# A three-way bf16 split before or after the one-hot mask, in the second edge pass of a two-layer graph network

## The chip, the cores and the metric

The kernel runs on one core of a Trainium2 chip. The metric is the device time of one execution in microseconds, and the median over several executions is what is compared. In the profile, PE is TensorE (PEld its weight loads), DVE is VectorE, ACT is ScalarE, POOL is GpSimd and SP is SyncE; a trailing q means the engine's sequencer.

## The reference, cut to what matters

Two message-passing layers over 50,000 nodes and 850,000 edges. The change touches only the second half of layer 1, in which each edge takes the row of its destination node from a table, multiplies it with a matrix computed from the edge's attributes, and is averaged into its source node:

```python
w = _edge_weights(edge_attr, fc1_w1, fc1_b1, fc1_w2, fc1_b2)   # relu MLP, 48 -> 48 -> 320
wa = w[:, :NS * NS].reshape(E, NS, NS)                          # NS = 16, NV = 4
wb = w[:, NS * NS:].reshape(E, NV, NS)
s = s0[dst]
v = v0[dst]
path_a = jnp.einsum('ei,eij->ej', s, wa)
path_b = jnp.einsum('eic,ec,eij->ej', v, sh1, wb) * float(1.0 / np.sqrt(3.0))
msg = (path_a + path_b) * float(1.0 / np.sqrt(NS + NV))
node1 = _seg_mean(msg, src, N)                                  # mean of the 16 numbers over the edges of a node
return _bn_scalar(node1, bn1_gs, bn1_bs)
```

## The kernel before, in words

The stages run one after another: laying out the edges, layer 0, the first edge pass of layer 1 (about 3,500 to 10,800 us of the profile), a sum over nodes, a batch norm that writes the table `s_tab`, and then the second edge pass, `back`, with which this case deals: 12,746 to 21,343 us, 40% of the span.

`back` goes over groups of 1,024 edges, 8 edges on each of 128 partitions (`TPG = 8`), 856 groups in all. Four input slots (`GPT = 4`) hold the edge rows `brow` and the gathered node rows `bxg`; products, hidden values, messages and one-hot matrices have two. For group g:

- SP loads the edge rows (`feed_back`). POOL issues 8 indirect gathers, one for each of the 8 edge columns (`gather`, L702, called in `back`): each reads 128 row numbers from `brow` and fetches 28 floats per partition from `s_tab` into `bxg`. Before columns 0, 2, 4 and 6 it waits for the product of group g - 2 of the same number (`R.prod`).
- PE turns the attributes (L1137), makes the hidden values (L1143) and the 320 weights of each edge, two columns at a time, into PSUM (`weights`, L1152, four steps k = 0 to 3). ACT copies and applies relu (L1411, L1417), and builds the one-hot matrix of each edge's position (`squares` L1423, `hot_nodes` L1430).
- DVE multiplies the weights in PSUM with the gathered rows (`multiply`, L1964, M0 to M3 below) and sums over the 20 inputs (`reduce_`, L1973, R0 to R3). It needs the group's gathers for `turn_vectors` (L1951) and `vectors` (L1956), which stand one group ahead, and adds the finished sums of group g - 2 into the output (`join` L2006, `add` L2016).

To add an edge's 16 numbers into its node exactly with bf16 matmuls, a message is split into three bf16 parts whose sum is the fp32 number. The upper half of each fp32 word is taken as its bf16 part (`bupper` is a view of the upper halves), and a subtraction leaves the rest. A node stands at one of 128 positions in one of four blocks; `blocks` (L1978, L1980) makes the mask of the edge's block, 8 x 4 numbers per partition, in PSUM beside the sums. `rest0` (L1985) and `rest1` (L1989) make the two rests on 8 x 16 numbers, and `spread` (L1996) multiplies all three parts with the mask: 8 x 4 x 48 bf16 numbers. PE's `nodes` (L1163) then multiplies the one-hot matrix with them, 8 matmuls of 192 columns.

All engines' orders are written out in the `body` functions. On DVE a group g runs: M0, rest0 of g - 1, M1, R0, rest1 of g - 1, M2, spread of g - 1, R1, join of g - 2, blocks, M3, R2, add, turn_vectors of g + 1, R3, add, vectors of g + 1. On PE: weights 0 and 1, hidden of g + 1, turning of g + 2, weights 2 and 3, nodes of g - 1.

Of the kernel before, what the change touches and what calls it, by code (L numbers as in the profile page):

```python
# [30 lines left out]
BF16 = mybir.dt.bfloat16  # L31
ALU = mybir.AluOpType
# [4 lines left out]
P = 128  # L37
TPG = 8
GPT = 4
EPT = 2 * GPT  # L40
EPG = P * TPG
# [3 lines left out]
NS, NV, SH = 16, 4, 3  # L45
H = 48
WN = NS * NS + NS * NV
NT = 5
L0 = 8 * NS
SLOT_AT, POS_AT, SH_AT, DST_AT, GATE_AT, S_AT, VEC_AT, ATTR_AT, ONE_AT, ROW = 0, 1, 2, 5, 6, 10, 26, 26, 38, 74  # L50
# [16 lines left out]
def build(nc, N, NG, x, src_cols, dst_cols, typ_cols, vec_cols, dst_row, attr, attr_rows, turn_no,  # L67
# [45 lines left out]
    with ExitStack() as ctx:  # L113
# [3 lines left out]
        def sem(name):  # L117
            return ctx.enter_context(nc.semaphore(name))
# [43 lines left out]
        fixed_sb, cnt8, tot, need, incl, begin, run0, older, gbin, zrow, spread = views  # L162
# [16 lines left out]
        def carve(sizes):  # L179
            views, at = [], 0  # L180
            for n in sizes:
                views.append(arena[:, at:at + n])
                at += n
            assert at <= ARENA, at
            return views
# [11 lines left out]
        c = sem("dve_step")  # L197
# [120 lines left out]
        for n in (EPT * EPG // 2, GPT * BHW // 2, 4 * SW):  # L318
# [26 lines left out]
        assert 4 * 4 * HROW <= NFIX + TPG * HB and S_AT + 3 * SW <= HROW  # L345


        v = carve([GPT * TPG * ROW, GPT * TPG * 32, 2 * 2 * WN, EPG, 2 * EPG // 2, 2 * TPG * 3 * NS,
                   2 * TPG * P // 2, TPG * P // 2, TPG * NV * SH, 8 * NS, 0, 2 * TPG * 4 * 3 * NS // 2, 4, TPG])
        brow = v[0].rearrange("p (s t c) -> p s t c", s=GPT, t=TPG)  # L350
        bxg = v[1].rearrange("p (s t c) -> p s t c", s=GPT, t=TPG)
        bprod = v[2].rearrange("p (s t w) -> p s t w", s=2, t=2)
        bhT = v[3].rearrange("p (s e) -> p s e", s=2)
        bea = v[4].rearrange("p (s e) -> p s e", s=2)
        bmsg = v[5].rearrange("p (s t q c) -> p s t q c", s=2, t=TPG, q=3)
        bupper = v[5].bitcast(BF16).rearrange("p (s t q c w) -> p s t q c w", s=2, t=TPG, q=3, w=2)[:, :, :, :, :, 1]
        bhot = v[6].bitcast(BF16).rearrange("p (s t n) -> p s t n", s=2, t=TPG)
        bsq = v[7].bitcast(BF16).rearrange("p (t n) -> p t n", t=TPG)
        bblk = pair[:, :, 24 * NS:24 * NS + TPG * 4].rearrange("p s (t m) -> p s t m", t=TPG)
        assert 24 * NS + TPG * 4 <= 512  # L360
        bspread = v[11].bitcast(BF16).rearrange("p (s t m w) -> p s t m w", s=2, t=TPG, m=4)
        four, blk = v[12], v[13]
        vtmp = v[8].rearrange("p (t j c) -> p t j c", j=NV, c=SH)
        bnew = v[9].rearrange("p (h w) -> p h w", h=2)
# [60 lines left out]
        class BackLoop:  # L425


            def __init__(r):
                r.ld = [sem(f"b_ld{s}") for s in range(GPT)]
                r.gathered = [sem(f"b_gathered{s}") for s in range(GPT)]  # L430
                r.turned = sem("b_turned")
                r.ea_copied = sem("b_ea_copied")
                r.hid = sem("b_hid")
                r.relu = sem("b_relu")
                r.weights = sem("b_weights")
                r.prod = sem("b_prod")
                r.red = sem("b_red")
                r.vec_terms = sem("b_vec_terms")
                r.squared = sem("b_squared")
                r.blk = sem("b_blk")  # L440
                r.blocks = sem("b_blocks")
                r.rested = sem("b_rested")
                r.vec = sem("b_vec")
                r.hot = sem("b_hot")
                r.rest = sem("b_rest")
                r.parted = sem("b_parted")
                r.summed = sem("b_summed")
                r.joined = sem("b_joined")
                r.added = sem("b_added")
# [474 lines left out]
        def _(pe):  # L924
# [203 lines left out]
            def back():  # L1128
# [27 lines left out]
                def nodes(g, s, first):  # L1156
                    pe.wait_ge(R.hot, g + 1)
                    pe.wait_ge(R.parted, g + 1)
                    if not first:
                        pe.wait_ge(R.joined, g - 1)  # L1160
                    for h in range(2):
                        for t in range(4):
                            last = pe.matmul(pair[:, s % 2, h * 12 * NS:(h + 1) * 12 * NS], bhot[:, s % 2, 4 * h + t, :],  # L1163
                                             bspread[:, s % 2, 4 * h + t].rearrange("p m w -> p (m w)"), start=t == 0, stop=t == 3)
                    last.then_inc(R.summed, 1)

                def body(it, first, last):
# [291 lines left out]
        def _(dve):  # L1459
# [482 lines left out]
            def back(into):  # L1942
# [15 lines left out]
                def multiply(g, s, k, first):  # L1958
                    dve.wait_ge(R.weights, 4 * g + k + 1)
                    if k == 0:  # L1960
                        dve.wait_ge(R.vec, g + 1)
                    if not (first and k < 2):
                        dve.wait_ge(R.red, 4 * g + k - 1)
                    tt(bprod[:, k % 2].rearrange("p t (j i) -> p t j i", i=I),  # L1964
                       wide[k % 2][:, :, 0:WN].rearrange("p t (j i) -> p t j i", i=I),
                       bxg[:, s, 2 * k:2 * k + 2, 12:12 + I].unsqueeze(2).broadcast_to([P, 2, J, I]),
                       ALU.mult).then_inc(R.prod, 1)

                def reduce_(g, s, k, first):
                    dve.wait_ge(R.prod, 4 * g + k + 1)  # L1970
                    if k == 0 and not first:
                        dve.wait_ge(R.parted, g - 1)
                    red(bmsg[:, s % 2, 2 * k:2 * k + 2, 0, :], bprod[:, k % 2].rearrange("p t (j i) -> p t j i", i=I),  # L1973
                        AX, ALU.add).then_inc(R.red, 1)

                def blocks(g, s, it):
# [3 lines left out]
                    tt(bblk[:, s % 2], blk.unsqueeze(2).broadcast_to([P, TPG, 4]),  # L1980
                       four.unsqueeze(1).broadcast_to([P, TPG, 4]), ALU.is_equal).then_inc(R.blocks, 1)

                def rest0(g, s):
                    dve.wait_ge(R.red, 4 * g + 4)
                    tt(bmsg[:, s % 2, :, 1, :], bmsg[:, s % 2, :, 0, :], bupper[:, s % 2, :, 0, :], ALU.subtract).then_inc(R.rest, 1)  # L1985

                def rest1(g, s):
                    dve.wait_ge(R.rest, g + 1)
                    tt(bmsg[:, s % 2, :, 2, :], bmsg[:, s % 2, :, 1, :], bupper[:, s % 2, :, 1, :], ALU.subtract).then_inc(R.rested, 1)  # L1989

                def spread(g, s, first):
                    dve.wait_ge(R.rested, g + 1)
                    dve.wait_ge(R.blocks, g + 1)
                    if not first:
                        dve.wait_ge(R.summed, g - 1)
                    tt(bspread[:, s % 2], bupper[:, s % 2].rearrange("p t q c -> p t (q c)").unsqueeze(2).broadcast_to([P, TPG, 4, 3 * NS]),  # L1996
                       bblk[:, s % 2].unsqueeze(3).broadcast_to([P, TPG, 4, 3 * NS]), ALU.mult).then_inc(R.parted, 1)

                def bins_of(g):
                    return [half_bin(2 * g + h, h) for h in range(2)]  # L2000
# [17 lines left out]
                def body(it, first, last):  # L2018
                    for s in range(GPT):
                        g = it * GPT + s  # L2020
                        f = first and s == 0
                        before, two = (s - 1) % GPT, (s - 2) % GPT
                        joins = not (first and s < 2)
                        more = not (last and s == GPT - 1)
                        multiply(g, s, 0, f)
                        if not f:
                            rest0(g - 1, before)
                        multiply(g, s, 1, f)
                        reduce_(g, s, 0, first and s < 2)
                        if not f:  # L2030
                            rest1(g - 1, before)
                        multiply(g, s, 2, f)
                        if not f:
                            spread(g - 1, before, first and s < 3)
                        reduce_(g, s, 1, False)
                        if joins:
                            at = bins_of(g - 2)
                            join(g - 2, two, first and s < 3)
                        blocks(g, s, it)
                        multiply(g, s, 3, f)  # L2040
                        reduce_(g, s, 2, False)
                        if joins:
                            add(g - 2, 0, at[0])
                        if more:
                            turn_vectors(g + 1, (s + 1) % GPT, it + (s + 1) // GPT)
                        reduce_(g, s, 3, False)
                        if joins:
                            add(g - 2, 1, at[1])
                        if more:
                            vectors(g + 1, (s + 1) % GPT)  # L2050
# [5 lines left out]
                    body(it, False, False)  # L2056
                body(last_turn, False, True)
                end = last_turn * GPT + (GPT - 1)
                rest0(end, GPT - 1)
                rest1(end, GPT - 1)  # L2060
                spread(end, GPT - 1, False)
                for g, s in ((end - 1, GPT - 2), (end, GPT - 1)):
                    at = bins_of(g)
                    join(g, s, False)
# [162 lines left out]
```

## Time and profile before

| | us |
|---|---|
| median of 3 runs | 21445.28 |
| lowest, highest | 21428.77, 21470.49 |
| the profiled execution's own time | 21428.77 |
| its span | 21426.9 |
| DVE busy, of the span | 18726.9 (87%) |
| POOL busy | 15260.3 (71%) |
| PE busy | 14864.9 (69%) |
| ACT busy | 11891.7 (55%) |

Busy shares are over the whole span and several stages; what a change in one stage is worth is read from a window inside that stage. An indirect DMA of POOL counts as busy while POOL makes it; the transfer itself is the DMA queues' time.

### The profile page before, as it was taken

To read this page: it belongs to the slowest core of one execution; us is meant where nothing else is said; L and a number is where in the kernel's file an instruction comes from. 1 tells how busy PE (TensorE), PEld (TensorE's weight loads), DVE (VectorE), ACT (ScalarE), POOL (GpSimd) and SP (SyncE) were. 2 spreads that over 40 slices of the span, in tenths; PEclk is the share of its full clock that TensorE was granted. 3 is DMA by queue.
4 is the path that set the end of the run, shared out by engine and by line. 5 is a ranking of instruction groups with operands and counts; after the bars stand their busy time and mean duration, and the time that the engine had idled before them with its cause. 6 is when DMAs were issued, how large, how long until landed. Compare 5 with 4: busy or idle time off the path is not lost. (4 is left out here: it accounts for less than half of the span.)

```text
span 21426.9 us, 431318 instructions
## 1 busy us (share of the span) xinstructions
PE 14864.9 (69%) x100949; PEld 8460.1 (39%) x100949; DVE 18726.9 (87%) x34632; ACT 11891.7 (55%) x25942; POOL 15260.3 (71%) x17363
## 2 busy tenths in 40 slices
PE   6555777777777777777666647777777777777775
PEld 2553333333443444444466633333333333333332
DVE  8338888889999989999888889999999999999999
ACT  1003444447888888888899954444444444444443
POOL 0775777777777777777777757777777777777776
PEclk6777888788888888888766667777777777777777
DMA  5223333333333333333222222222222222222222
GB/s 169 73 70 109 104 104 106 106 104 101 102 106 102 101 102 107 101 101 103 83 32 32 32 37 42 42 41 42 41 42 42 42 42 42 42 41 42 41 42 38
DMA packets 1980248, 1527.91 MB, mean 71 GB/s; under 512 B 1365171, under 2 KB 1761203, under 8 KB 1924053
## 3 DMA queue, kind: packets, MB, share of 16 engines
q1 hardware_dynamic: 1496774, 1074.38, 17.9%
q0 software_dynamic: 461632, 418.91, 9.4%
q10 hardware_dynamic: 21456, 31.22, 0.4%
q14 instruction: 356, 2.92, 0.0%
q8 instruction: 30, 0.49, 0.0%
HBM read 1174.25 MB, written 348.96 MB: 71 GB/s over the span
## 5 line engine op out<-in xcount | busy, mean ns | idle before, releaser
L795 POOL DMA_INDIRECT rows_d<-arena x6656 | 6514.1, 979 | 2478.3 <-issue 1922.4
L702 POOL DMA_INDIRECT arena<-s_tab,arena x6848 | 6489.7, 948 | 2241.2 <-issue 1826.6
L1052 PE MATMUL wide<-w,arena 64*128 64x320 f32 x13312 | 2862.0, 538 | 1709.7 <-DVE arena L1783 1698.3
L1152 PE MATMUL wide<-w,arena 64*128 64x320 f32 x13696 | 3579.0, 631 | 412.1 <-DVE arena L1964 354.7
L1417 ACT ACTIVATE arena<-duo,b 128x512 f32<-128x512 f32 x856 | 588.1, 687 | 4703.1 <-PE duo L1143 4691.7
L1964 DVE TENSOR_TENSOR arena<-wide,arena 128x640 f32<-128x640 f32 x3424 | 2811.3, 821 | 378.7 <-PE wide L1152 229.6
L1792 DVE TENSOR_REDUCE arena<-arena 128x40 f32<-128x640 f32 x3328 | 2691.2, 809 | 219.0 <-DMA rows_d<-arena 218.9
L1973 DVE TENSOR_REDUCE arena<-arena 128x32 f32<-128x640 f32 x3424 | 2770.9, 809 | 0.0
L1783 DVE TENSOR_TENSOR arena<-wide,arena 128x640 f32<-128x640 f32 x3328 | 2700.2, 819 | 64.6 <-PE wide L1052 28.3
L1052 PEld LDWEIGHTS wide<-w,arena 64*128 64x128 f32 x13312 | 1235.4, 213 | 2888.5 <-DVE arena L1783 2598.3
L1163 PE MATMUL pair<-arena 128*128 128x192 bf16 x6848 | 847.6, 276 | 2033.3 <-ACT arena L1430 1131.4
L1152 PEld LDWEIGHTS wide<-w,arena 64*128 64x128 f32 x13696 | 1462.8, 249 | 1735.0 <-DVE arena L1964 1372.6
L1423 ACT ACTIVATE arena<-ids,arena 128x128 bf16<-128x128 f16 x6848 | 2082.0, 389 | 0.1
L1305 ACT ACTIVATE arena<-bins,arena 128x98 bf16<-128x98 f32 x6656 | 1864.0, 362 | 0.0
L1163 PEld LDWEIGHTS pair<-arena 128*128 128x128 bf16 x6848 | 608.5, 107 | 2496.5 <-issue 1544.8
L1996 DVE TENSOR_TENSOR arena<-arena,pair 128x1536 bf16<-128x1536 bf16 x856 | 1491.7, 1743 | 0.0
L1918 DVE TENSOR_SCALAR T<-ids,arena 128x512 bf16<-128x512 f16 x3300 | 1241.6, 441 | 283.0 <-DMA arena<-rows_d 277.0
L1143 PE MATMUL duo<-arena,w 128*128 128x512 f32 x1712 | 1382.2, 899 | 0.7 <-ACT arena L1411 0.7
L1031 PE MATMUL duo<-arena,w 128*128 128x512 f32 x1664 | 1362.0, 912 | 0.0
L1386 ACT ACTIVATE T<-ids,arena 128x512 bf16<-128x512 f16 x1500 | 984.4, 713 | 170.3 <-DMA arena<-rows_d 138.1
L1019 PE MATMUL pair<-T,tri 128*128 128x490 bf16 x1664 | 551.5, 417 | 742.4 <-DVE T L1806 714.9
L1298 ACT ACTIVATE arena<-duo,b 128x512 f32<-128x512 f32 x832 | 566.4, 681 | 851.0 <-PE duo L1031 849.4
(257 smaller groups left out, 26031.3 us busy)
## 6 DMA issues: line engine op xcount, KB each, us to landing
arena<-rows_d SPq DMA_DIRECT2D x1712, 148.0 KB
arena<-in_attr SPq DMA_DIRECT2D x208, 1024.0 KB
T<-rel SPq DMA_DIRECT2D x208, 1024.0 KB
arena<-in_attr_rows SPq DMA_DIRECT2D x208, 768.0 KB
arena<-s_tab,arena POOLq DMA_INDIRECT x6848
rows_d<-arena POOLq DMA_INDIRECT x6656
arena<-rows_d SPq DMA_DIRECT2D x1200, 52.0 KB, 2.3
T<-rows_d SPq DMA_DIRECT2D x512, 52.0 KB
```

The lines of the kernel that those rows point to most:

```text
L702: pool.indirect_dma_start(out=dst_, out_offset=None, in_=tab, in_offset=bass.IndirectOffsetOnAxis(ap=idx, axis=0)).then_inc(signal, 16)
L795: pool.indirect_dma_start(out=rows_d, out_offset=bass.IndirectOffsetOnAxis(ap=ui[:, s % GPT, t:t + 1], axis=0), in_=M[:, s % GPT, t, :], i ...
L1052: last = pe.matmul(wide[k % 2][:, j, 0:WN], hT[half, s % 2, k * P:(k + 1) * P], w2_sb[0][half, :], start=True, stop=True)
L1152: last = pe.matmul(wide[k % 2][:, j, 0:WN], bhT[half, s % 2, k * P:(k + 1) * P], w2_sb[1][half, :], start=True, stop=True)
L1163: last = pe.matmul(pair[:, s % 2, h * 12 * NS:(h + 1) * 12 * NS], bhot[:, s % 2, 4 * h + t, :], bspread[:, s % 2, 4 * h + t].rearrange("p ...
L1305: last = act.activation(bin_sq[:, t * NB:(t + 1) * NB], bins98[:, 0:NB], ACT.Square, scale=-1.0, bias=sd[:, s, t:t + 1])
L1423: last = act.activation(bsq[:, t, :], ids512[:, 0:P], ACT.Square, scale=-1.0, bias=brow[:, s, t, POS_AT:POS_AT + 1])
L1783: tt(prod[:, k % 2].rearrange("p t (j i) -> p t j i", i=I), wide[k % 2][:, :, 0:WN].rearrange("p t (j i) -> p t j i", i=I), xg[:, s % GPT, ...
L1792: red(M[:, s % GPT, k:TPG:4, GATE_AT:GATE_AT + J], prod[:, k % 2].rearrange("p t (j i) -> p t j i", i=I), AX, ALU.add).then_inc(R.red, 1)
L1964: tt(bprod[:, k % 2].rearrange("p t (j i) -> p t j i", i=I), wide[k % 2][:, :, 0:WN].rearrange("p t (j i) -> p t j i", i=I), bxg[:, s, 2 * ...
L1973: red(bmsg[:, s % 2, 2 * k:2 * k + 2, 0, :], bprod[:, k % 2].rearrange("p t (j i) -> p t j i", i=I), AX, ALU.add).then_inc(R.red, 1)
L1996: tt(bspread[:, s % 2], bupper[:, s % 2].rearrange("p t q c -> p t (q c)").unsqueeze(2).broadcast_to([P, TPG, 4, 3 * NS]), bblk[:, s % 2]. ...
```

## The change

The order of masking and splitting is turned round. `masked` first multiplies the fp32 messages with the mask, 8 x 4 x 16 numbers, into part 0 of `bpart`; `rest0` and `rest1` then make the two rests from the masked numbers, so all three instructions go over 8 x 4 x 16 = 512 fp32 numbers. A number times 0 or 1 splits into the same parts as before or into zeros. The mask `bblk` moves from PSUM to the arena in SBUF. `nodes` reads the upper halves of `bpart` directly, with one 16-bit number in every 4 bytes, where it read packed bf16 before. The order on DVE becomes M0, masked, M1, R0, rest0, M2, R1, rest1, join.

```diff
-        v = carve([GPT * TPG * ROW, GPT * TPG * 32, 2 * 2 * WN, EPG, 2 * EPG // 2, 2 * TPG * 3 * NS,
-                   2 * TPG * P // 2, TPG * P // 2, TPG * NV * SH, 8 * NS, 0, 2 * TPG * 4 * 3 * NS // 2, 4, TPG])
+        v = carve([GPT * TPG * ROW, GPT * TPG * 32, 2 * 2 * WN, EPG, 2 * EPG // 2, 2 * TPG * NS,
+                   2 * TPG * P // 2, TPG * P // 2, TPG * NV * SH, 8 * NS, 2 * TPG * 4, 2 * TPG * 4 * 3 * NS, 4, TPG])
...
-        bblk = pair[:, :, 24 * NS:24 * NS + TPG * 4].rearrange("p s (t m) -> p s t m", t=TPG)
-        bspread = v[11].bitcast(BF16).rearrange("p (s t m w) -> p s t m w", s=2, t=TPG, m=4)
+        bblk = v[10].rearrange("p (s t m) -> p s t m", s=2, t=TPG)
+        bpart = v[11].rearrange("p (s t m q c) -> p s t m q c", s=2, t=TPG, m=4, q=3)
+        bupper = v[11].bitcast(BF16).rearrange("p (s t m q c w) -> p s t m q c w", s=2, t=TPG, m=4, q=3, w=2)[:, :, :, :, :, :, 1]
...
                             last = pe.matmul(pair[:, s % 2, h * 12 * NS:(h + 1) * 12 * NS], bhot[:, s % 2, 4 * h + t, :],
-                                             bspread[:, s % 2, 4 * h + t].rearrange("p m w -> p (m w)"), start=t == 0, stop=t == 3)
+                                             bupper[:, s % 2, 4 * h + t].rearrange("p m q c -> p (m q c)"), start=t == 0, stop=t == 3)
...
-                def rest0(g, s):
+                def masked(g, s, first):
                     dve.wait_ge(R.red, 4 * g + 4)
-                    tt(bmsg[:, s % 2, :, 1, :], bmsg[:, s % 2, :, 0, :], bupper[:, s % 2, :, 0, :], ALU.subtract).then_inc(R.rest, 1)
-
-                def rest1(g, s):
-                    dve.wait_ge(R.rest, g + 1)
-                    tt(bmsg[:, s % 2, :, 2, :], bmsg[:, s % 2, :, 1, :], bupper[:, s % 2, :, 1, :], ALU.subtract).then_inc(R.rested, 1)
-
-                def spread(g, s, first):
-                    dve.wait_ge(R.rested, g + 1)
                     dve.wait_ge(R.blocks, g + 1)
                     if not first:
                         dve.wait_ge(R.summed, g - 1)
-                    tt(bspread[:, s % 2], bupper[:, s % 2].rearrange("p t q c -> p t (q c)").unsqueeze(2).broadcast_to([P, TPG, 4, 3 * NS]),
-                       bblk[:, s % 2].unsqueeze(3).broadcast_to([P, TPG, 4, 3 * NS]), ALU.mult).then_inc(R.parted, 1)
+                    tt(bpart[:, s % 2, :, :, 0, :], bmsg[:, s % 2].unsqueeze(2).broadcast_to([P, TPG, 4, NS]),
+                       bblk[:, s % 2].unsqueeze(3).broadcast_to([P, TPG, 4, NS]), ALU.mult).then_inc(R.masked, 1)
+
+                def rest0(g, s):
+                    dve.wait_ge(R.masked, g + 1)
+                    tt(bpart[:, s % 2, :, :, 1, :], bpart[:, s % 2, :, :, 0, :], bupper[:, s % 2, :, :, 0, :], ALU.subtract).then_inc(R.rest, 1)
+
+                def rest1(g, s):
+                    dve.wait_ge(R.rest, g + 1)
+                    tt(bpart[:, s % 2, :, :, 2, :], bpart[:, s % 2, :, :, 1, :], bupper[:, s % 2, :, :, 1, :], ALU.subtract).then_inc(R.parted, 1)
```

DVE's instructions inside the loop of `back`, before (M0 to R1 of one group; `arena` and `wide` are the SBUF arena and the weights' PSUM, `pair` the PSUM of sums and mask, names in brackets are the semaphores waited for):

```order
L1964 TENSOR_TENSOR arena<-wide,arena 128x640 [waits b_red]
L1985 TENSOR_TENSOR arena<-arena 128x8x16 [waits b_red]
L1959 REGISTER_ALU
L1964 TENSOR_TENSOR arena<-wide,arena 128x640 [waits b_red,b_weights]
L1973 TENSOR_REDUCE arena<-arena 128x2x16 [waits b_parted,b_prod]
L1989 TENSOR_TENSOR arena<-arena 128x8x16 [waits b_rest]
L1959 REGISTER_ALU
L1964 TENSOR_TENSOR arena<-wide,arena 128x640 [waits b_red,b_weights]
L1996 TENSOR_TENSOR arena<-arena,pair 128x1536 [waits b_summed,b_blocks,b_rested]
L1973 TENSOR_REDUCE arena<-arena 128x2x16 [waits b_prod]
```

The same stretch on DVE with the change (line numbers from 1963 on are one lower or otherwise moved: L1963 is `multiply`, L1972 `reduce_`, L1987 `masked`, L1992 `rest0`, L1996 `rest1`):

```order
L1963 TENSOR_TENSOR arena<-wide,arena 128x640 [waits b_red]
L1987 TENSOR_TENSOR arena<-arena 128x32x16 [waits b_summed,b_blocks,b_red]
L1958 REGISTER_ALU
L1963 TENSOR_TENSOR arena<-wide,arena 128x640 [waits b_red,b_weights]
L1972 TENSOR_REDUCE arena<-arena 128x32 [waits b_masked,b_prod]
L1992 TENSOR_TENSOR arena<-arena 128x32x16 [waits b_masked]
L1958 REGISTER_ALU
L1963 TENSOR_TENSOR arena<-wide,arena 128x640 [waits b_red,b_weights]
L1972 TENSOR_REDUCE arena<-arena 128x32 [waits b_prod]
L1996 TENSOR_TENSOR arena<-arena 128x32x16 [waits b_rest]
```

The three instructions sit where the old rests sat, except that the last one now stands behind R1 and the long one before R1 is gone. No other engine's order changes.

## Rows read from the trace of the kernel before

**Rows 1.** The page's span, and busy time by engine.

```profile
span 21426.9 us, 431318 instructions
PE 14864.9 (69%) x100949; PEld 8460.1 (39%) x100949; DVE 18726.9 (87%) x34632; ACT 11891.7 (55%) x25942; POOL 15260.3 (71%) x17363
```

**Rows 2.** Busy time by engine in a stretch: stretch, length, engines, PE clock, DMA, GB/s.

```profile
14000.00:20000.00 6000.00, 4291.66 (x17942) 2093.45 (x17941) 5662.99 (x10769) 2712.56 (x6578) 4535.29 (x4787) 0.78 0.23 42
```

**Rows 3.** POOL's gathers, 14,000 to 20,000 us: durations; idle time before them (us, times).

```profile
L702 POOL DMA_INDIRECT arena<-s_tab,arena x4787: 938/944/1071, 13999.4 to 19999.3; - x200
...
  issue: 1275.7, 4181
  DVE arena L1964: 189.3, 606
```

**Rows 4.** The chain that ended last, 17,000 to 17,022 us: shares, and one piece.

```profile
by line: issue 48.9%; POOL arena L702 36.6%; DMA arena<-s_tab,arena 11.1%; DVE T L2016 0.9%; DVE arena L1973 0.8%; DVE arena L1956 0.8%; DVE arena L1964 0.5%; POOLq L902 0.4%; DVE arena L1951 0.4%; DVEq L1963 0.3%; DVEq L1955 0.2%; POOLq L9
...
17017.26 2.44 DMA arena<-s_tab,arena
```

**Rows 5.** DVE's groups, 14,000 to 20,000 us: busy us, mean ns | idle before.

```profile
L1996 DVE TENSOR_TENSOR arena<-arena,pair 128x1536 bf16<-128x1536 bf16 x598 | 1042.1, 1743 | 0.0
...
L1989 DVE TENSOR_TENSOR arena<-arena 128x128 f32<-128x128 f32 x598 | 172.8, 289 | 0.0
```

**Rows 6.** DVE in order of time: start us, duration us, what [idle before].

```profile
17009.90 0.24 DVE L1951 TENSOR_TENSOR arena<-arena 128x96 f32<-128x96 f32 x1
17010.06 0.80 DVE L1973 TENSOR_REDUCE arena<-arena 128x32 f32<-128x640 f32 x1
17010.79 0.21 DVE L2016 TENSOR_TENSOR T<-T,arena 128x64 f32 x1
...
17011.36 0.82 DVE L1964 TENSOR_TENSOR arena<-wide,arena 128x640 f32<-128x640 f32 x1 [0.19 <-DVE arena L1956]
17012.10 0.28 DVE L1985 TENSOR_TENSOR arena<-arena 128x128 f32<-128x128 f32 x1
17012.29 0.82 DVE L1964 TENSOR_TENSOR arena<-wide,arena 128x640 f32<-128x640 f32 x1
...
17014.69 1.74 DVE L1996 TENSOR_TENSOR arena<-arena,pair 128x1536 bf16<-128x1536 bf16 x1
17016.35 0.81 DVE L1973 TENSOR_REDUCE arena<-arena 128x32 f32<-128x640 f32 x1
...
17019.72 0.32 DVE L1951 TENSOR_TENSOR arena<-arena 128x96 f32<-128x96 f32 x1
```

**Rows 7.** POOL in order of time, the same stretch.

```profile
17017.26 0.94 POOL L702 DMA_INDIRECT arena<-s_tab,arena  x1 [0.30 <-issue]
17018.51 0.94 POOL L702 DMA_INDIRECT arena<-s_tab,arena  x1 [0.30 <-issue]
```

**Rows 8.** DVE and POOL in order of time, a stretch at 19,820 us.

```profile
19820.21 0.28 DVE L1989 TENSOR_TENSOR arena<-arena 128x128 f32<-128x128 f32 x1
19820.24 1.07 POOL L702 DMA_INDIRECT arena<-s_tab,arena  x1 [0.30 <-issue]
...
19821.15 1.74 DVE L1996 TENSOR_TENSOR arena<-arena,pair 128x1536 bf16<-128x1536 bf16 x1
...
19821.61 0.94 POOL L702 DMA_INDIRECT arena<-s_tab,arena  x1 [0.30 <-issue]
```

**Rows 9.** POOL, then DVE, in the first edge pass at 7,980 us.

```profile
7979.32 0.97 POOL L795 DMA_INDIRECT rows_d<-arena  x1 [0.30 <-issue]
7980.60 1.23 POOL L795 DMA_INDIRECT rows_d<-arena  x1 [0.31 <-issue]
...
7980.50 0.49 DVE L1774 TENSOR_SCALAR arena<-T,spare 128x1024 bf16<-128x1024 bf16 x1 [0.34 <-DVE arena L1792]
```

**Rows 10.** PE in order of time, behind the spread at 17,014.69 us.

```profile
17016.67 1.46 PE L1163 MATMUL pair<-arena 128*128 128x192 bf16 x8 [2.69 <-DVE arena L1996]
17018.06 2.22 PE L1152 MATMUL wide<-w,arena 64*128 64x320 f32 x8
```

More of the change, by code:

```diff
@@ L354, in build @@
         bea = v[4].rearrange("p (s e) -> p s e", s=2)
-        bmsg = v[5].rearrange("p (s t q c) -> p s t q c", s=2, t=TPG, q=3)
-        bupper = v[5].bitcast(BF16).rearrange("p (s t q c w) -> p s t q c w", s=2, t=TPG, q=3, w=2)[:, :, :, :, :, 1]
+        bmsg = v[5].rearrange("p (s t c) -> p s t c", s=2, t=TPG)
         bhot = v[6].bitcast(BF16).rearrange("p (s t n) -> p s t n", s=2, t=TPG)
         bsq = v[7].bitcast(BF16).rearrange("p (t n) -> p t n", t=TPG)
-        bblk = pair[:, :, 24 * NS:24 * NS + TPG * 4].rearrange("p s (t m) -> p s t m", t=TPG)
-        assert 24 * NS + TPG * 4 <= 512
-        bspread = v[11].bitcast(BF16).rearrange("p (s t m w) -> p s t m w", s=2, t=TPG, m=4)
+        bblk = v[10].rearrange("p (s t m) -> p s t m", s=2, t=TPG)
+        bpart = v[11].rearrange("p (s t m q c) -> p s t m q c", s=2, t=TPG, m=4, q=3)
+        bupper = v[11].bitcast(BF16).rearrange("p (s t m q c w) -> p s t m q c w", s=2, t=TPG, m=4, q=3, w=2)[:, :, :, :, :, :, 1]
         four, blk = v[12], v[13]
@@ L441, in __init__ @@
                 r.blocks = sem("b_blocks")
-                r.rested = sem("b_rested")
+                r.masked = sem("b_masked")
                 r.vec = sem("b_vec")
@@ L1971, in reduce_ @@
                     if k == 0 and not first:
-                        dve.wait_ge(R.parted, g - 1)
-                    red(bmsg[:, s % 2, 2 * k:2 * k + 2, 0, :], bprod[:, k % 2].rearrange("p t (j i) -> p t j i", i=I),
+                        dve.wait_ge(R.masked, g - 1)
+                    red(bmsg[:, s % 2, 2 * k:2 * k + 2, :], bprod[:, k % 2].rearrange("p t (j i) -> p t j i", i=I),
                         AX, ALU.add).then_inc(R.red, 1)
@@ L2026, in body @@
                         if not f:
-                            rest0(g - 1, before)
+                            masked(g - 1, before, first and s < 3)
                         multiply(g, s, 1, f)
@@ L2030, in body @@
                         if not f:
+                            rest0(g - 1, before)
+                        multiply(g, s, 2, f)
+                        reduce_(g, s, 1, False)
+                        if not f:
                             rest1(g - 1, before)
[L2032 to L2035, printed above, removed]
                         if joins:
@@ L2058, in back @@
                 end = last_turn * GPT + (GPT - 1)
+                masked(end, GPT - 1, False)
                 rest0(end, GPT - 1)
                 rest1(end, GPT - 1)
-                spread(end, GPT - 1, False)
                 for g, s in ((end - 1, GPT - 2), (end, GPT - 1)):
```

## The prediction

> **What bounds the kernel now.** I read the page first, then the window of the second edge pass, then POOL's gathers, the chain of waits, and last DVE and POOL side by side in order of time.
>
> The page points at DVE: 87% busy over the span against POOL's 71% [rows 1]. Inside the pass it looks stronger still: in 6,000 us DVE is busy 5663 and POOL 4535 [rows 2]. But the gathers tell otherwise. There are 4787 in that window, eight to a group, so 598.4 groups and 10.03 us per group. They take 4535.3 us, and the idle time before them is 1275.7 + 189.3 us [rows 3], together the whole 6,000. The reader is to see that this idle time isn't free: each gather stands 0.30 us behind the one before, 0.94 + 0.30 us, a step of 1.25 [rows 7]. The 606 gaps put down to a DVE multiply average 0.31 us, the same as the 4181 of "issue" (0.31): POOL passes that wait without stopping. Eight steps are 10.0 us, so of the 10.03 only some 0.03 isn't POOL's own pace. The chain agrees: in 22 us it is 85% POOL's issue and gathers and 11% the landing of one [rows 4]. DVE is nearly as full, yet it is POOL that sets the pace, and DVE waits for a landing now and then: at 17,019.72 its L1951 starts 2.46 us behind the gather issued at 17,017.26 [rows 4, 6, 7].
>
> **DVE's own cost.** By start to start, a 128-number instruction costs 0.19 to 0.20 us (17,012.10 to 17,012.29) and the spread of 1536 costs 1.66 (14.69 to 16.35) [rows 6]. The slope is (1.66 - 0.20) / 1408 = 1.04 ns a number, so 512 numbers cost 0.20 + 384 x 0.00104 = 0.60 us. Per group two rests and the spread go, 2 x 0.20 + 1.66 = 2.06; three of 0.60 come, 1.80. DVE saves 0.26 us a group, 856 x 0.26 = 223 us. The mask of 32 numbers goes to SBUF instead of PSUM; I put it at nothing, since neither is on POOL's path. The saving itself lies beside POOL's 10.0 us: it can take away at most the 0.03, 26 us.
>
> **What the new instructions do to the gathers.** In [rows 8], L1989, which has both inputs in SBUF, starts 0.03 us before a gather does; that gather takes 1.07 instead of 0.94, 0.13 longer, which is 128 numbers at 1.04 ns: the gather is held until DVE has streamed its numbers. 0.94 us later, the spread runs for 1.74 us with one input in SBUF and the mask in PSUM, and the gather that starts in the middle of it takes 0.94. So the longest instruction of the group costs POOL nothing, and the short ones do, if they stand across the start of a gather. That these rests are so short, 289 ns on average and 128 numbers [rows 5], is why the largest gather is 1071 ns and the median 944 [rows 3]. For a longer instruction the nearest row is in the first edge pass, where L1774, an instruction of another kind, starts 0.10 us before a scatter and makes it 1.23 instead of 0.97, 0.26 longer [rows 9].
>
> With the change masked, rest0 and rest1 each have both inputs in SBUF and stream for 512 x 1.04 = 0.53 us. Held gathers lengthen POOL's step directly. Two workings:
>
> By chance of phase: one instruction covers a gather's start with probability 0.53 / 1.25 and holds it half its length, 0.53 x 0.53 / (2 x 1.25) = 0.11 us. Three are 0.34 us; the two old rests gave 2 x 0.007. Net 0.33 us a group, 279 us.
>
> By a walk in time: if POOL is the bound, DVE waits at L1951 for the eighth gather in every group, and this ties the phases. Let L1951 start at 0, as at 17,019.72; the eighth gather was at -2.46, the next at -1.21, then 0.04, 1.29, 2.54. From [rows 6], M0 starts at 1.46 (17,009.90 to 17,011.36) and what follows it at 2.20. So masked streams from 2.20 to 2.73 and holds the gather of 2.54 for 0.19. The following ones stand at 3.98 and 5.23. M1 at 2.80, R0 at 3.54 (a multiply costs 0.74), rest0 at 4.27 (a reduce 0.73), until 4.80: no gather starts. M2 at 4.87, R1 at 5.61, rest1 at 6.34 until 6.87: it holds the gather of 6.48 for 0.39. The eighth is at 8.12, lands at 8.12 + 2.46 = 10.58, and that is the period; DVE would be there at 9.37 and waits. That is 0.55 us a group over 10.03, 471 us.
>
> The two differ by where three instructions happen to stand, and the landing that ties them scatters. I take the middle, 375 us or 0.44 us a group. The profiled execution took 21,428.8 us, 16.5 below the median of the runs shown, so the sum is 21,804 by its own time and 21,820 against the median. From both sides: without any hold the term is -26 us; with all three instructions standing at their worst across a gather it is 3 x 0.53 = 1.59 us a group, or 1,360 us, which the spacing excludes, since masked and rest0 lie 2.07 us apart, 0.82 modulo 1.25.
>
> The Trainium skill (SBUF — State Buffer, "Who interferes with whom") says that a DVE instruction with two SBUF inputs contends with a GpSimd instruction that reads SBUF, which the held gather in [rows 8] bears out. The same section says that a probe had not seen `tensor_tensor` stall DMA, and infers that descriptor generation needs only the write side. By that the sum would be -26 us, a rival below; [rows 8] speak against it.
>
> **The other edits.** `parted` comes with the end of rest1 at about 7.02 (6.34 + 0.68 of duration) where it came with that of the spread at 14.69 + 1.74 - 9.90 = 6.5. PE then needs 1.46 us for its eight matmuls and 2.22 for weights 0 and 1 of the next group [rows 10]: 8.5, and weights 0 by half of 2.22, 9.6, against the next M0 at 10.58 + 1.46 = 12.04. Reading every second 16-bit number isn't in these rows; from nothing to a doubling to 2.9 us, it stays under cover (11.05). The register loads for the join stood under the spread and now stand under R1 and rest1, 1.33 us; what would show there falls into DVE's wait of a microsecond. The waits of masked are for work of the group before and for sums two groups back, long done.
>
> **Rivals.**
> 1. Gathers aren't held by these instructions, or by no more than today. Then POOL's 10.0 us stays and the change is hidden: 21,445 - 26 to 21,445. For it: most gathers, even ones in the median, show no hold. Against it: [rows 8]. Chance 0.11.
> 2. Faster: the gaps put down to DVE's multiply are true waits, and POOL could go at (4535 + 1276) / 598.4 = 9.71 us a group, below DVE's 9.77 (10.03 - 0.26). It decides if 189.3 us of such gaps vanish as DVE gets faster. Then the whole 223 us comes through: 21,222. Against: 0.31 us before every gather whoever released it. Chance 0.04.
> 3. PE is late: the spaced operand makes the eight matmuls longer than 12.04 - 7.02 - 1.11 = 3.9 us. At 4.4 us, three times today's, M0 is 0.5 us late, which makes some 400 us on top of nothing else if holds are absent: 21,850. Chance 0.04.
> 4. The phases fall worse than in my walk, two holds near their full 0.53: from 0.65 us a group on, over 22,000. Chance 0.07.
>
> **How the numbers follow.** The forecast, held gathers between 0.18 and 0.65 us a group, has 0.74: 21,600 to 22,000, and 21,820 in it. The range is these bounds; outside are rivals 1, 2 and 4, 0.22, less the upper part of the first that a small hold would give. A measurement of this kernel can tell about 0.2%, 43 us, from no change. Slower: 0.74 + 0.04 + 0.07 = 0.85; same: rival 1, 0.11; faster: rival 2, 0.04.
>
> **What would show it.** The gathers' number stays and their mean rises from 947 ns (4535.29 / 4787) to about 1000 (0.44 / 8 = 55 ns more), with a maximum near 1.47 us, and the long ones start inside L1987, L1992 or L1996 of the new kernel and never inside multiplies or reduces. The 0.30 us gaps stay. DVE's busy share in the pass falls from 94% to about 88%, with its new idle time before the instruction that was L1951, released by the gathers' DMA, in nearly every group. The three new instructions take about 0.68 us each. I am wrong if the gathers stay at 944 to 950 ns, if the period falls under 10.0 us, or if DVE's idle time stands before the multiplies, released by PE.

## The result, and the profile after

The changed kernel takes 22,008.96 us (median of 4 runs, 22,000.34 to 22,013.42) against 21,444.0 for the kernel before: 1.026 times as long, 95% interval 1.0246 to 1.0273. It is slower by 565 us, as the sign of the forecast had it, but 189 us above the 21,820 forecast and 9 us above the range.

The page's busy line, the window of the pass, POOL's gathers, DVE's groups in that window, and a landing in the chain of waits, of the kernel after (columns as in [rows 1 to 5]; all line numbers are one lower or moved, L701 is the gather, L1987, L1992 and L1996 are masked, rest0 and rest1, L1950 is `turn_vectors`):

```profile
PE 14649.8 (67%) x100949; PEld 8462.0 (38%) x100949; DVE 18535.4 (84%) x34632; ACT 11892.1 (54%) x25942; POOL 15844.2 (72%) x17363
...
14000.00:20000.00 6000.00, 3886.67 (x16826) 1964.39 (x16826) 5184.02 (x10096) 2543.12 (x6166) 4632.68 (x4487) 0.81 0.22 39
...
L701 POOL DMA_INDIRECT arena<-s_tab,arena x4487: 940/944/1458, 14000.3 to 19999.4; - x196
...
  issue: 1239.0, 4066
  DVE arena L1963: 128.3, 421
...
L1996 DVE TENSOR_TENSOR arena<-arena 128x512 f32<-128x512 f32 x561 | 381.7, 680 | 0.0
...
L1950 DVE TENSOR_TENSOR arena<-arena 128x96 f32<-128x96 f32 x561 | 146.4, 261 | 698.3 <-DMA arena<-s_tab,arena 698.2
...
17012.98 2.62 DMA arena<-s_tab,arena
```

The same 6,000 us now hold 4487 gathers where they held 4787 [rows 2, 3], so a group takes 10.70 us instead of 10.03: 0.67 x 856 = 574 us, which covers the whole loss of 565. DVE works less, 18,535 us against 18,727 [rows 1], and waits more: 698 us before L1950, for the gathered rows, in a window that knew such a wait only now and then. POOL's busy time rose by 584 us over the span (15,260.3 to 15,844.2) with the same number of instructions. The median gather is still 944 ns; the mean is 1032 (4632.68 / 4487), the longest 1458. So a few gathers in each group have become long. What a gather takes beyond its own 0.94 us is called its hold below.

One group in order of time, DVE first and then POOL (start us, duration us, what, idle before it):

```profile
17004.84 0.26 DVE L1950 TENSOR_TENSOR arena<-arena 128x96 f32<-128x96 f32 x1 [1.35 <-DMA arena<-s_tab,arena]
...
17007.06 0.68 DVE L1987 TENSOR_TENSOR arena<-arena 128x512 f32<-128x512 f32 x1
...
17009.11 0.68 DVE L1992 TENSOR_TENSOR arena<-arena 128x512 f32<-128x512 f32 x1
...
17011.17 0.68 DVE L1996 TENSOR_TENSOR arena<-arena 128x512 f32<-128x512 f32 x1
...
17015.61 0.26 DVE L1950 TENSOR_TENSOR arena<-arena 128x96 f32<-128x96 f32 x1 [1.25 <-DMA arena<-s_tab,arena]
...
17007.16 1.40 POOL L701 DMA_INDIRECT arena<-s_tab,arena  x1 [0.30 <-issue]
17008.87 0.95 POOL L701 DMA_INDIRECT arena<-s_tab,arena  x1 [0.30 <-issue]
17010.12 0.94 POOL L701 DMA_INDIRECT arena<-s_tab,arena  x1 [0.30 <-issue]
17011.36 1.31 POOL L701 DMA_INDIRECT arena<-s_tab,arena  x1 [0.30 <-issue]
17012.98 0.94 POOL L701 DMA_INDIRECT arena<-s_tab,arena  x1 [0.31 <-issue]
```

masked starts at 17,007.06, a gather 0.10 later: it takes 1.40 us instead of 0.94. rest1 starts at 17,011.17, a gather 0.19 later: 1.31. rest0 stands between two gathers and costs nothing in this group. These are the two holds of the prediction's walk, masked 0.46 long here and rest1 0.37, where the walk had 0.19 and 0.39. Over all groups of the pass, masked's holds average 0.34 us a group and rest1's 0.36.

### The profile page after: what moved, and what is told of

Read it like the earlier page. It is cut to its first block and busy times, and to the rows that moved or that the text cites. A ratio compares the mean times of both kernels' runs of the same rounds, so it can differ in the third digit from the quotient of the medians.

```text
span 22008.2 us, 431318 instructions
## 1 busy us (share of the span) xinstructions
PE 14649.8 (67%) x100949; PEld 8462.0 (38%) x100949; DVE 18535.4 (84%) x34632; ACT 11892.1 (54%) x25942; POOL 15844.2 (72%) x17363
## 5 line engine op out<-in xcount | busy, mean ns | idle before, releaser
L701 POOL DMA_INDIRECT arena<-s_tab,arena x6848 | 7071.4, 1033 | 2233.3 <-issue 1892.1
L1051 PE MATMUL wide<-w,arena 64*128 64x320 f32 x13312 | 2862.0, 538 | 1727.2 <-DVE arena L1782 1716.0
L1151 PE MATMUL wide<-w,arena 64*128 64x320 f32 x13696 | 3345.1, 599 | 966.1 <-DVE arena L1963 959.6
L1963 DVE TENSOR_TENSOR arena<-wide,arena 128x640 f32<-128x640 f32 x3424 | 2809.4, 821 | 149.9 <-DVE arena L1955 121.5
L1972 DVE TENSOR_REDUCE arena<-arena 128x32 f32<-128x640 f32 x3424 | 2769.2, 809 | 0.0
L1162 PE MATMUL pair<-arena 128*128 128x192 bf16 x6848 | 1021.1, 311 | 2274.4 <-DVE arena L1996 1083.0
L1162 PEld LDWEIGHTS pair<-arena 128*128 128x128 bf16 x6848 | 718.8, 118 | 2744.3 <-issue 2299.0
L1030 PE MATMUL duo<-arena,w 128*128 128x512 f32 x1664 | 1363.9, 914 | 0.0
L1142 PE MATMUL duo<-arena,w 128*128 128x512 f32 x1712 | 1311.5, 857 | 0.7 <-ACT arena L1410 0.7
L1950 DVE TENSOR_TENSOR arena<-arena 128x96 f32<-128x96 f32 x856 | 223.4, 261 | 1090.5 <-DMA arena<-s_tab,arena 1090.2
```

What stands on the lines that cost most here:

```text
L701: pool.indirect_dma_start(out=dst_, out_offset=None, in_=tab, in_offset=bass.IndirectOffsetOnAxis(ap=idx, axis=0)).then_inc(signal, 16)
L1030: pe.matmul(banks[0][:, :], w1_sb[0][:, :], ea[:, s, :], start=True, stop=True).then_inc(R.hid, 1)
L1051: last = pe.matmul(wide[k % 2][:, j, 0:WN], hT[half, s % 2, k * P:(k + 1) * P], w2_sb[0][half, :], start=True, stop=True)
L1151: last = pe.matmul(wide[k % 2][:, j, 0:WN], bhT[half, s % 2, k * P:(k + 1) * P], w2_sb[1][half, :], start=True, stop=True)
L1963: tt(bprod[:, k % 2].rearrange("p t (j i) -> p t j i", i=I), wide[k % 2][:, :, 0:WN].rearrange("p t (j i) -> p t j i", i=I), bxg[:, s, 2 * ...
L1972: red(bmsg[:, s % 2, 2 * k:2 * k + 2, :], bprod[:, k % 2].rearrange("p t (j i) -> p t j i", i=I), AX, ALU.add).then_inc(R.red, 1)
```

## Experiments

Each is the changed kernel with one edit, but for spread_sbuf, which is the kernel before with one edit. Each was timed beside the kernel before on one chip. The kernel before itself read 21,431.5 to 21,463.5 us in these sets, so a difference between kernels of different sets is good to some 30 us.

**One input in PSUM.** The same instructions, but none of the three has two SBUF inputs. The rests subtract the mask, so the split is left out.

```diff
-        bblk = v[10].rearrange("p (s t m) -> p s t m", s=2, t=TPG)
+        bblk = pair[:, :, 24 * NS:24 * NS + TPG * 4].rearrange("p s (t m) -> p s t m", t=TPG)
...
-                    tt(bpart[:, s % 2, :, :, 1, :], bpart[:, s % 2, :, :, 0, :], bupper[:, s % 2, :, :, 0, :], ALU.subtract)
+                    tt(bpart[:, s % 2, :, :, 1, :], bpart[:, s % 2, :, :, 0, :], bblk[:, s % 2].unsqueeze(3).broadcast_to([P, TPG, 4, NS]), ALU.subtract)
...                                                  (rest1 likewise)
```

> The changed kernel with the same three instructions of 512 numbers, but each with one input in SBUF and one in PSUM: the mask goes back to PSUM, and rest0 and rest1 subtract the mask (in PSUM) instead of the upper halves, which leaves the split out (wrong rests, same sizes). Theory, gathers held by DVE instructions with two SBUF inputs: no long gathers are left, mean back to about 945 ns, period 10.0 us a group, 21,400 to 21,450 us. Rival 1, the loss comes from the new order, from DVE's instructions as such or from the spaced operand of the matmuls: all of these are unchanged, so it stays near 22,009 us. Rival 2, only part is the hold: in between, 21,600 to 21,900.

21,414.24 us, ratio 0.9991 to the kernel before (0.9981 to 1.0). POOL's gathers and the last of the three instructions, same window:

```profile
L701 POOL DMA_INDIRECT arena<-s_tab,arena x4797: 940/944/1032, 14000.0 to 19999.1; - x200
...
L1996 DVE TENSOR_TENSOR arena<-arena,pair 128x512 f32<-128x512 f32 x600 | 406.3, 677 | 0.0
...
L1950 DVE TENSOR_TENSOR arena<-arena 128x96 f32<-128x96 f32 x599 | 157.8, 263 | 337.4 <-DMA arena<-s_tab,arena 337.0
```

The instruction takes 677 ns where it took 680, DVE's order and the spaced operand of the matmuls are those of the changed kernel, and the whole loss is gone, with 595 us less than the changed kernel: in the window no gather is over 1032 ns. In the changed kernel 797 of the 818 gathers that start within 0.53 us behind masked's start are held by more than 0.1 us; here it is none of 784. So the cause is where the second input lies. It also settles what the saving on DVE is worth: the period is 10.01 us, 0.02 less than before, and the interval reaches up to no change.

**The mask alone back in PSUM.** The first line of the edit above, without the others.

> The changed kernel with the mask back in PSUM, so masked has one SBUF input and the two rests still have two. Theory with tied phases: masked's hold of 0.4 us a group goes, and with it rest1 moves against the gathers; if the eighth gather lands 2.6 us after its start, as in the changed kernel, rest1 falls between two gathers and the period is 10.0 (21,430 us), if 2.45, rest1 holds one for 0.4 (10.5, 21,850 us); in any case the answer isn't simply the sum less masked's own share (10.3, 21,680). Theory with phases by chance: two instructions x 0.11 us, 10.2, 21,620 us. Rival, no hold: 22,009 us.

21,607.54 us (1.0082; 1.0065 to 1.0098). The window has 10.23 us a group, and no gather is held by masked:

```profile
L701 POOL DMA_INDIRECT arena<-s_tab,arena x4694: 940/944/1467, 13999.6 to 19999.9; - x196
```

Over the pass 403 of the 6848 gathers are longer than 1.22 us, all but a few at the start of rest1: it holds one in somewhat under half the groups and misses in the others. That is neither answer of the walk alone, but both by turns, and by the walk's own condition: behind a landing of up to 2.5 us, 391 of 436 groups have one long gather; behind a longer landing, 4 of 373. The average comes near the estimate by chance, which is no proof of that way of working.

**The spread with two SBUF inputs.** The kernel before, with the mask moved to SBUF as the change does, and nothing else.

```diff
-                   2 * TPG * P // 2, TPG * P // 2, TPG * NV * SH, 8 * NS, 0, 2 * TPG * 4 * 3 * NS // 2, 4, TPG])
+                   2 * TPG * P // 2, TPG * P // 2, TPG * NV * SH, 8 * NS, 2 * TPG * 4, 2 * TPG * 4 * 3 * NS // 2, 4, TPG])
...
-        bblk = pair[:, :, 24 * NS:24 * NS + TPG * 4].rearrange("p s (t m) -> p s t m", t=TPG)
+        bblk = v[10].rearrange("p (s t m) -> p s t m", s=2, t=TPG)
```

> The kernel before with one thing changed, the mask in SBUF instead of PSUM, so that the spread of 1536 numbers has two SBUF inputs. It streams for 1.6 us, longer than POOL's step, so it holds a gather in every group. Theory with tied phases: it starts 4.8 us behind the gathered rows' first reader, where a gather stands at 4.9 to 5.05, so the hold is 1.35 to 1.5 us, period 11.3 to 11.5, 22,550 to 22,700 us, with gathers up to 2.5 us long. By chance of phase the hold is 1.6 - 0.62 = 1.0 and the time 22,280 us. Rival, the loss belongs to the new order or to the three instructions: nothing of these is here, 21,445 us.

22,697.35 us (1.0591; 1.0573 to 1.0609), at the upper end of the walk's range. DVE and POOL in order of time:

```profile
17001.91 1.75 DVE L1996 TENSOR_TENSOR arena<-arena 128x1536 bf16<-128x1536 bf16 x1
17001.97 2.51 POOL L702 DMA_INDIRECT arena<-s_tab,arena  x1 [0.30 <-issue]
```

The same instruction that ran over gathers at no cost [rows 8] now holds one for 1.57 us. The spread itself takes 1.75 us, as before. This is the plainest sight of the hold: its length is what the DVE instruction has left to stream, and POOL pays it, not DVE.

**More work for DVE.** Two kernels put an instruction ahead of masked to move it against the gathers.

```diff
+                            dve.memset(zero[:, 0:192], 0.0)                                    # pad192
+                            red(zero[:, ZW - 1:ZW], zero[:, 0:420], AX, ALU.add)               # pad420
                             masked(g - 1, before, first and s < 3)
```

> The changed kernel with more work: a memset of 192 numbers on DVE ahead of masked, some 0.25 us in every group. Theory with tied phases: masked now starts behind the gather that it held, and rest1 behind the next that it would hold, only rest0 touches one; period 10.2 to 10.3, 21,600 to 21,700 us, faster than the changed kernel by 300 to 400 us though DVE does 0.25 us more; if the landing is under 2.55 us the hold stays near 0.75 and the time near 22,000. Rival 1, DVE's work decides: 22,009 + 856 x 0.25 = 22,220 us. Rival 2, phases by chance: 0.34 us of hold whatever the pad, no change against the 22,009 us.

> The changed kernel with a reduce over 420 numbers (one SBUF input, result unused) on DVE ahead of masked, about 0.5 us more work in every group; a reduce, since the memset of pad192 took 0.14 us by start to start and its place across a gather's start went with long gathers too. Theory with tied phases: masked starts at 2.70 behind the gathered rows' first reader, behind the gather of 2.38 to 2.55 that it holds now; rest0 at 4.77 to 5.30 holds the next one for 0.2 to 0.4, rest1 at 6.84 starts behind another. Period 10.25 to 10.45, 21,640 to 21,800 us: 200 to 370 us faster than the changed kernel with 0.5 us more DVE work a group. Rival 1, DVE's work decides: 22,009 + 856 x 0.5 = 22,440. Rival 2, phases by chance: no change against 22,009.

pad192 missed: 22,129.36 us (1.0325; 1.0308 to 1.0342), slower than the changed kernel, where 21,600 to 21,700 was expected. The memset did move masked, by 0.21 us behind the gathered rows' first reader (median 2.42 against 2.22), and in 456 of the 856 groups the gather now starts ahead of masked, as was wanted. But it starts while the memset runs, and is held through the memset and masked together:

```profile
17014.05 0.22 DVE L2026 MEMSET zero<- 128x192 f32 x1
17014.19 0.63 DVE L1987 TENSOR_TENSOR arena<-arena 128x512 f32<-128x512 f32 x1
...
17014.06 1.56 POOL L701 DMA_INDIRECT arena<-s_tab,arena  x1 [0.30 <-issue]
```

All 456 are held, by up to 0.63 us; the longest gather of all, 1599 ns, is held by 0.66, where masked streams for 0.53. In pad420, where a reduce stands in the memset's place, 539 gathers start in the last 0.13 us ahead of masked and none is held. So a memset, which has no input at all, holds a gather at least when an instruction with two SBUF inputs follows; a memset alone was not tested.

pad420 came out as expected: 21,654.14 us (1.0090; 1.0073 to 1.0107), 355 us faster than the changed kernel with 0.5 us more work on DVE in every group. The pad, masked and rest0 on DVE, and three of the gathers:

```profile
17004.76 0.58 DVE L2026 TENSOR_REDUCE zero<-zero 128x1 f32<-128x420 f32 x1
17005.26 0.68 DVE L1987 TENSOR_TENSOR arena<-arena 128x512 f32<-128x512 f32 x1
...
17007.31 0.68 DVE L1992 TENSOR_TENSOR arena<-arena 128x512 f32<-128x512 f32 x1
...
17005.17 0.94 POOL L701 DMA_INDIRECT arena<-s_tab,arena  x1 [0.30 <-DVE arena L1963]
17006.42 0.94 POOL L701 DMA_INDIRECT arena<-s_tab,arena  x1 [0.31 <-issue]
17007.67 1.14 POOL L701 DMA_INDIRECT arena<-s_tab,arena  x1 [0.30 <-issue]
```

masked now starts 0.09 behind a gather and ends before the next, and rest0 holds one for 0.20. The loss depends on the places of the three instructions, and 0.5 us more work on DVE didn't lengthen the group.

**The landing.** In the trace after, the eighth gather's landing took 2.62 us, in [rows 4] 2.44. Across the kernels the median, over the groups in which DVE waited, was about 2.40 where the eighth gather started before SP's two loads of edge rows (148 KB each) were released, and 2.62 to 2.65 where it started 0.2 us or more behind that.

```diff
                             sp.wait_ge(R.turned, g - (GPT - 1))
+                            sp.wait_ge(R.prod, 4 * (g - (GPT - 1)) + 1)
```

> The changed kernel with SP's loads of edge rows held back until the first multiply of the next group (a wait on R.prod added in feed_back), so they are no longer released just before the eighth gather starts. Theory: the landing of that gather took 2.63 us instead of 2.40 because the loads of 151 KB run beside it; it goes back to 2.40, masked then holds its gather for about 0.15 instead of 0.38, rest1 stays at 0.37, the period falls by 0.23 to 10.47 and the time to about 21,810 us. Rival 1, the landing's 0.23 us has another cause: stays at 2.63 and 22,009 us. Rival 2, the loads come too late for POOL: slower than 22,009, with POOL waiting for the rows.

21,873.57 us (1.0192; 1.0175 to 1.0209), 135 us faster than the changed kernel. A landing, then masked (L1988 here) and its gather:

```profile
17017.44 2.40 DMA arena<-s_tab,arena
...
17001.19 0.68 DVE L1988 TENSOR_TENSOR arena<-arena 128x512 f32<-128x512 f32 x1
...
17001.44 1.25 POOL L702 DMA_INDIRECT arena<-s_tab,arena  x1 [0.30 <-DVE arena L1964]
```

The landing is back at 2.40 (median 2.41), and the gather starts 0.25 behind masked instead of 0.10, held for 0.31 in this group and 0.15 on average. So the loads beside the last gather do lengthen its landing, and through the tied phases the later landing comes back to POOL as a longer hold by masked. It costs once and not twice: POOL doesn't wait for a landing, so along POOL only the hold counts. The period is 10.53, 0.06 over what was expected: masked's average hold fell by 0.19 (0.34 to 0.15) where 0.23 was expected, and 0.02 are new short holds by L1951.

**Halves.** Each of the three as two instructions of 256 numbers, one right behind the other.

```diff
-                    tt(bpart[:, s % 2, :, :, 2, :], bpart[:, s % 2, :, :, 1, :], bupper[:, s % 2, :, :, 1, :], ALU.subtract).then_inc(R.parted, 1)
+                    for c in (slice(0, 4), slice(4, 8)):
+                        last = tt(bpart[:, s % 2, c, :, 2, :], bpart[:, s % 2, c, :, 1, :], bupper[:, s % 2, c, :, 1, :], ALU.subtract)
+                    last.then_inc(R.parted, 1)
...                                                  (masked and rest0 likewise)
```

> The changed kernel with each of masked, rest0 and rest1 done as two instructions of 256 numbers, each 0.27 us of streaming with two SBUF inputs, 0.07 us more DVE work each. Theory: a hold can't be longer than the instruction, so no gather over 0.94 + 0.27 = 1.21 us; by chance of phase 6 x 0.27 x 0.27 / (2 x 1.25) = 0.17 us a group, by tied phases 0.1 to 0.35, so period 10.1 to 10.35, 21,520 to 21,730 us. Rival, the total streaming time with two inputs decides (a share of a port, not a hold): as the changed kernel or a little more, 22,009 to 22,060 us.

21,734.19 us (1.0125; 1.0109 to 1.0142), 4 us above what was expected, and the sharpest statement fell: gathers of up to 1467 ns in the window. One of them, with the two halves of rest1 (L2001, merged in one row, start to start 0.34):

```profile
12843.61 0.76 DVE L2001 TENSOR_TENSOR arena<-arena 128x256 f32<-128x256 f32 x2
...
12843.73 1.46 POOL L701 DMA_INDIRECT arena<-s_tab,arena  x1 [0.30 <-issue]
```

It is held for 0.52 us, through both halves. Of the 390 gathers that start under rest1's first half, 385 are held to the end of the second; of the 411 under masked's first half, none is, and all go on when the first half has streamed. Why the one pair lets a gather in between and the other doesn't stays open.

**Halves apart.** A multiply, a reduce or the join between the halves (order M0, masked a, M1, masked b, R0, rest0 a, M2, rest0 b, R1, rest1 a, join, rest1 b), with the mask in SBUF (apart), in PSUM (apart_psum), and in PSUM with the join's register loads moved ahead of R1 (apart_early).

> The changed kernel with each of the three instructions in two halves of 256 numbers, as in halves, but a multiply, a reduce or the join between the two, none of which has two SBUF inputs. In halves the second half of rest1 followed its first at once and a gather was held through both, up to 1.47 us. Theory, a hold ends where DVE starts an instruction with at most one SBUF input: no gather over 0.94 + 0.27 = 1.21 us apart from a few; by chance of phase 0.17 us a group, so period about 10.1 to 10.25, 21,500 to 21,640 us, under the 21,734 of halves. Rival, the order of the halves doesn't matter and holds of 0.5 come back: 21,730 us or more.

> apart with the mask in PSUM, so the two halves of masked hold nothing and only four halves of the rests can. Theory: by chance of phase 4 x 0.03 = 0.12 us a group, 10.0 to 10.2, 21,430 to 21,590 us; at best POOL's own pace, which one_input showed at 21,414 us, and no measurable gain over the kernel before. Rival, PE or the longer DVE sequence (0.2 us more) becomes the bound: over 21,640 us.

> apart_psum with the register loads for the join (bins_of) moved ahead of R1. In apart_psum the holds were down to 0.14 us a group and no gather over 1.21 us, but the loads stood with only 0.33 us of DVE work ahead of them, and DVE waited 0.88 us of issue before the join in every group: 10.66 us, DVE the bound. Theory: with 1.07 us of M2 and rest0 ahead, most of that goes; DVE alone needs 10.66 - 0.88 = 9.8 to 10.1, POOL 10.0 and its holds 10.1 to 10.2: 21,450 to 21,600 us. Rival, the loads aren't what the 0.88 us was: 21,970 us again. No gain over the kernel before is expected, since POOL's eight gathers stay.

apart took 21,974.64 us (1.0254; 1.0237 to 1.0271), apart_psum 21,970.11 (1.0252; 1.0234 to 1.0269), both far over the expectation, and the reason is another. apart's gathers, and the join (L2021) and the wait before it in apart_psum:

```profile
L701 POOL DMA_INDIRECT arena<-s_tab,arena x4500: 938/944/1205, 13999.6 to 19999.6; - x196
```

```profile
L2021 DVE TENSOR_REDUCE arena<-pair 128x128 f32<-128x384 f32 x563 | 313.9, 558 | 497.3 <-issue 497.3
```

The statement about holds was right: with other work between the halves no gather is over 1205 ns, 0.94 + 0.27, and the hold is 0.15 us a group. But DVE stood idle 0.88 us (497.3 / 563) before the join for nothing that the profile names. DVE's sequencer reads the join's two bins from SBUF into registers there:

```profile
L1902 DVEq TENSOR_LOAD <-bin_sb x2: 300/302/303, 17006.7 to 17007.6; - x2
```

With the register work around them, the two reads keep the sequencer from 17,006.61 to 17,008.46, 1.85 us, and the join starts at 17,008.50. In the kernel before, M2 and the spread ran over all of that; here R1 and half of rest1 do, and end at about 17,007.6. That made DVE the bound at 10.66 us.

apart_early: 21,634.51 us (1.0085; 1.0068 to 1.0101), 336 us faster by moving those reads alone, but 35 us over the expectation. The wait moved with the reads and isn't gone:

```profile
L1972 DVE TENSOR_REDUCE arena<-arena 128x32 f32<-128x640 f32 x2337 | 1899.1, 813 | 358.6 <-issue 358.6
```

358.6 us over some 585 groups are 0.61 us: the reads run from 17,006.42 to 17,008.19 in one group, and DVE's queued work (M2 and half of rest0) ends at about 17,007.5. No kernel here beats the one before by more than its measurement can tell.

**All kernels together.** POOL's eight steps take 9.99 us (8 x 1.249). Add a kernel's holds over the pass, per group, and its period comes out to 0.01 us in all but the three apart kernels: before 0.03 and 10.03, changed 0.71 and 10.70, one_input 0.02 and 10.01, mask_psum 0.24 and 10.23, spread_sbuf 1.51 and 11.50, pad192 0.85 and 10.84, pad420 0.28 and 10.27, load_later 0.54 and 10.53, halves 0.38 and 10.37. The apart kernels, with DVE's extra wait, lie above that sum: 0.15 and 10.66 for apart, 0.23 and 10.26 for apart_early.

## Why the prediction was wrong, step by step

**POOL sets the pace: right.** one_input takes DVE's saving, leaves no long holds and gains 21 us, against the 26 that the prediction gave as the most.

**DVE's own cost: right.** 0.60 us by start to start was forecast for 512 numbers; masked to the multiply behind it is 17,007.06 to 17,007.65.

**Two SBUF inputs across a gather's start hold it: right**, shown from both sides by one_input and spread_sbuf. The inference in the Trainium skill (SBUF — State Buffer, "Who interferes with whom") that descriptor generation needs only the write side, and so isn't stopped by a `tensor_tensor`, didn't hold for these gathers, one of which was held for 1.57 us in the rows of spread_sbuf. What the runs show is the moment and the length of the hold; that it is POOL's reading of the row numbers from SBUF that is held is an explanation which no run here tests.

**The size of the term: wrong.** This is the step that failed. The prediction had the walk in time, 0.55 us a group, and the estimate by chance of phase, 0.33, and took "the middle, 375 us or 0.44 us a group". Measured is 0.67, made of 0.36 by rest1 and 0.34 by masked, less the 0.03 of holds in the kernel before. There was no ground for a middle: the prediction itself had said that DVE then waits for the eighth gather in every group, which ties the phases, and that excludes the estimate by chance. The walk alone was nearer, but it too fell short, for the reason in the next paragraph. The trace shows the ties at work: 534 waits before L1950 in 561 groups.

**The landing in the walk: 2.46 for 2.63 us.** With 2.63, masked at 2.20 meets a gather at 2.37 and holds it 0.36 instead of 0.19; the next starts are the same as in the walk, since they count from the end of the hold; the eighth gather at 8.12 lands at 10.75. Measured is 10.70, so with this one number the walk gives 0.72 x 856 = 616 us against 565. The 2.46 came from groups of the kernel before in which the eighth gather started ahead of SP's loads; load_later shows that these make the difference. The row was right, but the change moved what ran beside it.

**The range.** Its upper end, 22,000, was set at 0.65 us a group; rival 4, over 22,000, had a chance of 0.07 and is where the time fell, by 9 us. Not by its mechanism of two nearly full holds: two full ones would be 1.06 us a group, and these two are 0.70 together. They are the whole of the loss; the landing adds nothing beside them, it only sets how long masked's hold is.

**PE: right in effect.** The eight matmuls took 1.46 us behind the spread [rows 10] and 1.46 behind rest1 after (17,012.09), with the spaced operand. Single ones, before and after (shortest, median, longest, ns):

```profile
L1163 PE MATMUL pair<-arena x4784: 242/246/368, 14006.2 to 19995.3; 128*128 128x192 bf16 x200
...
L1162 PE MATMUL pair<-arena x4488: 244/341/366, 14003.5 to 19995.8; 128*128 128x192 bf16 x196
```

The shortest is the same, but the median rose. The eight take near 0.84 or near 1.46 us in both kernels, and the long form came in 148 groups before and in 423 after; what makes it more frequent isn't shown. It lies off POOL's path: DVE waited for PE before a multiply for 1.0 us in the whole window.

**What would show it**: the mean of the gathers came to 1032 ns, 32 above the stated 1000, which is the mis-sized term again; the longest, 1.458 for 1.47 us, DVE at 86% for 88, and the three at 0.68 us came near what was stated.

## What to carry to other kernels

Look for the engine whose steps follow one another at a fixed distance, even where its busy share is lower than another's; here eight gathers with about 0.30 us between them made 10.0 of 10.03 us. Before an instruction is moved or merged on one engine, ask which memory its inputs come from and what the bounding engine does at that moment: 0.26 us saved on DVE cost 0.67 us on POOL. And where one engine waits for another in every round, walk through one round with its times, for the phases are tied and an average over them isn't an estimate.

## What the runs showed of the hardware that was not expected

- A hold can run through two DVE instructions with two SBUF inputs that follow each other (0.52 us through two of 0.27 us): in 385 of 390 cases for rest1's halves, in none of 411 for masked's.
- A gather that starts while a memset of 192 numbers runs, with a two-input instruction right behind, was held in 456 of 456 cases, by up to 0.63 us; with a reduce in that place, in none of 539.
- An instruction that does nothing useful (pad420's reduce) made the changed kernel 355 us faster, by moving others.
- A landing of an indirect gather is 0.23 us longer (2.40 to 2.63) when two loads of 148 KB each are released 0.2 to 0.4 us before it starts.
- Reading two bin numbers from SBUF into registers keeps DVE's sequencer for 1.85 us, and the next DVE instruction starts behind them (17,008.50 in apart_psum). What the work already queued doesn't cover shows as idle time: 0.88 us a group in apart_psum and 0.61 in apart_early.
